# Start of a fused three-branch kernel: transfers on two queues, value weights waited for apart, clears later, three extra products on TensorE

**Profiler page.** How to read it: one execution, slowest core, us unless ns; L and a number is a source line. 1 busy time by engine, 2 the same in 40 slices (tenths; PEclk the granted TensorE clock), 3 DMA queues, 4 the chain that set the end, 5 groups by cost and what they waited for, 6 DMA issues and landing times.

```text
span 745.7 us, 13482 instructions
## 1 busy us (share of the span) xinstructions
PE 678.1 (91%) x4407; PEld 525.3 (70%) x4407; DVE 490.8 (66%) x1176; ACT 404.5 (54%) x837; POOL 125.9 (17%) x199
## 2 busy tenths in 40 slices
PE   2899899989989979899898888888999999999996
PEld 1677778768777755675576555545788888888896
DVE  3576566586667746556654674675478788778886
ACT  1465645655646545114211465366477878778775
POOL 5102300320220121322222730530100000000000
PEclk9999989999999998899999899899799999999999
DMA  2200200020052000000000000000061211121110
GB/s 76 85 2 4 71 11 4 14 67 0 4 154 67 2 1 0 2 2 1 0 2 10 1 1 2 0 0 0 5 155 44 72 43 56 56 56 34 31 32 8
DMA packets 25590, 21.89 MB, mean 29 GB/s; under 512 B 3766, under 2 KB 19516, under 8 KB 25551
## 3 DMA queue, kind: packets, MB, share of 16 engines
q1 hardware_dynamic: 25423, 21.23, 10.0%
q0 software_dynamic: 128, 0.16, 0.1%
HBM read 19.94 MB, written 1.28 MB: 28 GB/s over the span
## 4 chain that ended last, share of the span: by engine, by line
PE 75%; DVE 10%; issue 6%; DVEq 3%; ACT 3%; SPq 1%; POOL 1%; POOLq 0%; DMA 0%; ACTq 0%
PE ps L1130 14%; PE ps L1139 13%; PE ps L649 7%; PE ps L698 5%; PE ps L902 3%; PE ps L752 3%; PE ps L919 3%; PE ps L1031 3%; PE ps L897 2%; PE ps L1062 2%; PE ps L941 2%; PE ps L729 2%; PE ps L885 2%; PE ps L1076 2%; PE ps L781 1%
## 5 line engine op out<-in xcount | busy, mean ns | idle before, releaser
L1868 ACT ACTIVATE hid<-ps,vcol_f 128x512 f32<-128x512 f32 (+1 forms) x160 | 107.2, 675 | 43.1 <-PE ps L1130 43.1
L1626 DVE TENSOR_TENSOR hid_l<-hid,hid_h 128x512 fp32r<-128x512 f32 (+1 forms) x160 | 103.2, 648 | 35.7 <-ACT hid_h L1870 32.4
L1870 ACT ACTIVATE hid_h<-ps,vcol_f 128x512 fp32r<-128x512 f32 (+1 forms) x120 | 80.6, 672 | 0.0
L1678 ACT ACTIVATE prob<-ps,nmax 128x512 f32<-128x512 f32 x64 | 44.0, 687 | 53.8 <-DVE nmax L1190 51.6
L698 PE MATMUL ps<-v_tok,probT 128*128 128x128 f32 x512 | 71.8, 286 | 0.7 <-DVE seq L1205 0.4
L698 PEld LDWEIGHTS ps<-v_tok,probT 128*128 128x128 f32 x512 | 66.3, 202 | 3.0 <-issue 2.9
L1130 PE MATMUL ps<-y_h,w_h 128*128 (+2 forms) x160 | 61.2, 383 | 0.0
L1130 PE MATMUL ps<-y_l,w_h 128*128 (+2 forms) x160 | 61.2, 382 | 0.0
L1130 PE MATMUL ps<-y_h,w_l 128*128 (+2 forms) x160 | 61.1, 382 | 0.0
L1139 PE MATMUL ps<-hid_h,w_l 128*128 128x512 f32 (+1 forms) x160 | 59.7, 373 | 0.0
L1139 PE MATMUL ps<-hid_l,w_h 128*128 128x512 f32 (+1 forms) x160 | 59.5, 372 | 0.0
(11 more groups left out here) (281 smaller groups left out, 1413.0 us busy)
## 6 DMA issues: line engine op xcount, KB each, us to landing
gate_b<-gimg_d SPq DMA_DIRECT2D x32, 256.0 KB, 3.2
w<-in_L_txt_W SPq DMA_DIRECT2D x8, 256.0 KB, 2.8
w_raw<-in_L_ffn_W SPq DMA_DIRECT2D x8, 256.0 KB, 3.8
w_e<-in_L_ffn_W SPq DMA_DIRECT2D x8, 256.0 KB, 4.7
gate_b<-gtxt_d SPq DMA_DIRECT2D x8, 154.0 KB, 2.9
x_in<-in_x SPq DMA_DIRECT2D x4, 256.0 KB, 3.9
out<-seq SPq DMA_DIRECT2D x4, 256.0 KB
w_k<-in_L_txt_Wk SPq DMA_DIRECT2D x4, 64.0 KB, 2.0
```

Source lines behind the costliest of these rows:

```text
L1626: dve.tensor_tensor(hid_l[:, e % 2, f, 0:width], hid[:, n % 4, 0:width], hid_h[:, e % 2, f, 0:width].bitcast(F32), ALU.subtract).then_inc( ...
L1678: act.activation(prob[:, n % 2, :], ps[:, n % 2, :], ACT.Exp, bias=nmax[:, n:n + 1], accum_out=psum_e[:, n:n + 1]).then_inc(S["prob_ready" ...
L1868: op = act.activation(hid[:, n % 4, 0:width], ps[:, n % 4, 0:width], ACT.Gelu_apprx_tanh, bias=bias)
L1870: op = act.activation(hid_h[:, e % 2, f, 0:width], ps[:, n % 4, 0:width], ACT.Gelu_apprx_tanh, bias=bias)
```

**Starting point.**

- median of 3 runs: 747.14 us (745.32 to 747.43)
- profiled execution, its own time: 747.42 us
- its span: 745.7 us
- TensorE busy (PE): 678.1 us, 91%
- VectorE (DVE) / ScalarE (ACT) / GpSimd (POOL) busy: 490.8 / 404.5 / 125.9 us
- share of the last-ending chain on PE: 75%
- mean granted TensorE clock: 0.958

**Reference program.**

```python
proj = lambda f, w: jnp.einsum('blc,cd->bld', f, w)
qkv_ecg_intra = _attn(proj(ecg, w1), proj(ecg, w2), proj(ecg, w3), scale)   # w1, w2: 64x8, w3: 64x64
qkv_ecg_inter = _attn(proj(ecg, w4), proj(pcg, w5), proj(pcg, w6), scale)
...
x = item_emb[item_seq] + pos_emb[None, :s, :]        # text, padding mask from mask_BS_f1_0
...
h = h + _L0_attn_ref(_layernorm(h, axis=-1), ...)
h = h + _L0_ffn_ref(_layernorm(h, axis=-1), ...)
```

**Modification.** The four transfers of key weights and those of the padding row, the position rows and the first feed-forward bias move from SyncE's program to the head of ScalarE's. The value weights get a semaphore of their own, which TensorE waits for just ahead of the loop; DVE waits for eight transfers in place of twelve. GpSimd clears `ones` and `sT` after the last constant has been announced. TensorE runs one 128x512 fp32 product, which nothing reads, ahead of turning the first input, and two after it.

```diff
-            for name, chan, a in tokk:
-                sp.dma_start(w_qk_in[chan:D:2, 1, a, :], A[f"L0_tok_{name}"]).then_inc(S["qk_weights"], 16)
             for name, chan, a in tokv:
-                sp.dma_start(w_tv[chan:D:2, CH * a:CH * (a + 1)], A[f"L0_tok_{name}"]).then_inc(S["qk_weights"], 16)
+                sp.dma_start(w_tv[chan:D:2, CH * a:CH * (a + 1)], A[f"L0_tok_{name}"]).then_inc(S["v_weights"], 16)
...
-            param(vrow[VEC["b1"]:VEC["b1"] + LAYERS * KT, :], A["L0_txt_b1"].rearrange("l (j p) -> (l j) p", p=P))
-            param(pos[:, :], A["L0_txt_pos_emb"][0:TXT, :])
-            param(padrow[:, :, :], A["mask_BS_f1_0"].partition_broadcast(TXT))
...
-            pool.memset(ones[:, :], 1.0)
             pool.memset(causal01[:, :], 1.0)
-            pool.memset(sT[:, :, :], 0.0)
             pool.drain()
...
             pool.drain().then_inc(S["const_pool"], 1)
+            pool.memset(ones[:, :], 1.0)
+            pool.memset(sT[:, :, :], 0.0)
+            pool.drain()
...
+            def keep_warm(k):
+
+                for _ in range(k):
+                    pe.matmul(ps[:, 6, :], ident[:, :], ident[:, :].unsqueeze(1).broadcast_to([P, TT, P]), start=True, stop=True)
+
             pe.wait_ge(S["const_pool"], 2)
+            keep_warm(1)
             tok_turn_x(0)
+            keep_warm(2)
             pe.wait_ge(S["qk_repeated"], 1)
             tok_project_qk(0)
...
             pe.wait_ge(S["setup_done"], 1)
+            pe.wait_ge(S["v_weights"], 16 * 4)
...
-            dve.wait_ge(S["qk_weights"], 16 * 12)
+            dve.wait_ge(S["qk_weights"], 16 * 8)
...
+            tokk = [("w2", 0, 0), ("w5", 1, 1), ("w8", 1, 2), ("w11", 0, 3)]
+            act.wait_ge(S["const_pool"], 1)
+            for name, chan, a in tokk:
+                act.dma_start(w_qk_in[chan:D:2, 1, a, :], A[f"L0_tok_{name}"]).then_inc(S["qk_weights"], 16)
+            act.dma_start(padrow[:, :, :], A["mask_BS_f1_0"].partition_broadcast(TXT)).then_inc(S["params"], 16)
+            act.dma_start(pos[:, :], A["L0_txt_pos_emb"][0:TXT, :]).then_inc(S["params"], 16)
+            act.dma_start(vrow[VEC["b1"]:VEC["b1"] + LAYERS * KT, :], A["L0_txt_b1"].rearrange("l (j p) -> (l j) p", p=P)).then_inc(S["params"], 16)
             tok_xT(0)
```

More of the change, by code:

```diff
@@ L286, in fusion_kernel @@
         S = {}
-        for n in ("""const_pool x_loaded qk_weights qk_repeated qk_high params txt_ids txt_embed params_later setup_psum setup_done
+        for n in ("""const_pool x_loaded qk_weights v_weights qk_repeated qk_high params txt_ids txt_embed params_later setup_psum setup_done
                   proj_full xT_ready q_ready k_ready va_ready vb_ready
@@ L333, in _ @@
             tokw = [("w1", 0, 0), ("w4", 0, 1), ("w7", 1, 2), ("w10", 1, 3)]
-            tokk = [("w2", 0, 0), ("w5", 1, 1), ("w8", 1, 2), ("w11", 0, 3)]
             tokv = [("w3", 0, 0), ("w6", 1, 1), ("w9", 1, 2), ("w12", 0, 3)]
```

**Effect.** Run time stayed within half a per cent, down by 0.31%.

| | before | after |
|---|---|---|
| median of 14 runs | 745.71 us (743.65 to 747.43) | 743.80 us (741.48 to 744.97) |
| ratio | | 0.9969, 95% interval 0.9957 to 0.9981 |
| profiled execution | 747.42 us, span 745.7 | 742.39 us, span 740.6 |
| first projection, start and end | 11.92, 15.70 us | 9.30, 11.18 us |
| value projection of the first turn, start | 19.09 us | 16.46 us |

The change makes the kernel faster by 2.3 us (745.71 x 0.0031), with an interval of 1.4 to 3.2 us. The two profiled executions differ by 5.0 us, because that of before lies near the top of its runs and that of after near the bottom. So the traces show where work stands, and the runs show what it is worth.

The account below looks back on a forecast made before the run. The prediction took the kernel to be a single chain until the loop starts, then bound by a nearly always busy TensorE. Its sum was 747.1 - 4.2 - 0.8 = 742.1 us, range 738.5 to 746.0.

Parts of the forecast that it names:

- faster by over 0.3%: Whole kernel: the case that the change makes it faster by over 0.3%, given a chance of 0.82.
- TensorE stood waiting for twelve transfers where eight were used: Start: TensorE idles 6.92 us before the first projection, as DVE waits for twelve weight transfers but uses eight.
- the three products bring the clock up before the projection: Setup: the clock rises in the products, so the first projection takes 1.9 us and ends at 11.5, not 15.7.
- this lead of the projection, 4.2 us, passes on to the loop: Setup to loop: the first projection ends 4.2 us sooner, and what the start gains should reach the end.
- should be ready by then: Setup: parameters and constants, released from 2.9 us of issues and 1.8 us of clears, are ready by the projection's end.
- keeps its length: Setup on DVE: the work from first projection to values still takes 3.4 us.
- moving the clears releases 1.8 us of GpSimd's time: Setup on GpSimd: the constants are released from 1.8 us of clears.
- The 0.8 us added for the clock in the value projection: First turn: value projection still takes 3.78 us, now and then 1.9; 0.8 us of gain counted for that.

**Why the prediction was right and where it missed.**

The prediction gave 742.1 us, a range of 738.5 to 746.0, and faster by over 0.3% as the likeliest case. Measured were 743.8 us, and a ratio of 0.9969, which is just over 0.3%, with an interval (0.9957 to 0.9981) that reaches to both sides of it. The side and the range held. The gain forecast from 747.1 us was 5.0 us, the gain measured 2.3 us (1.4 to 3.2), so the sum was twice too large.

The main cause of the measured outcome is the four key transfers that go out on ScalarE's queue beside SyncE's, with DVE no longer waiting for value weights. They take the wait for weights and SyncE's late parameters out of the chain that starts the loop. With this alone the value projection of the first turn started at 15.66 instead of 19.09 us, and the kernel's ratio was 0.9965 (0.9947 to 0.9982), which is the gain of the whole change within the intervals. The first projection ended at 10.3 us there, and DVE waited for GpSimd's last constant until 13.4 us, so nothing that ends the projection still sooner could have started the loop sooner. The four moved issues and the separate wait weren't timed apart.

**That TensorE stood waiting for twelve transfers where eight were used** was right. In the trace after, DVE had the query and key weights at 5.9 us instead of 11.2.

**That the three products bring the clock up before the projection** was right in mechanism and size: the projection was forecast to end at 11.5 us and ended at 11.18, with 1.88 us instead of 3.78. The page "TensorE: Matmul & The Clock Gate" of the Trainium skill (What's actually happening) says that a busy TensorE goes from 1.2 to 2.4 GHz; the halved duration agrees with it.

**That this lead of the projection, 4.2 us, passes on to the loop** was the step that failed. I wrote that the constants "should be ready by then" and that what follows on DVE "keeps its length". Neither held. The projection ended 4.5 us sooner, but the value projection followed it after 5.28 us instead of 3.39, and so came 2.63 us sooner, not 4.2: the term was too large by 1.6 us. Of the 1.9 us that were added, 1.2 are DVE's operation on the padding row, which took 1.50 instead of 0.31 us beside the moved clears. The other 0.7 lie around the wait for GpSimd: DVE had finished with the projection at 12.60 us and stood idle for 0.50 us, until GpSimd's last constant came at 13.0. With the products taken out, the projection ended at 11.4 us, 0.25 us later, the value projection started at 16.29 us, and the ratio was 0.9961 (0.9944 to 0.9979), no worse than with them. With the products alone in the kernel before, the ratio was 1.0008 (0.9986 to 1.0030), where the setup still waited for the padding row's transfer until about 15.8 us. That wait was gone in the kernel after: SyncE's last small parameter was issued by 10.05 instead of 13.76 us, 3.7 us sooner, where the prediction counted 2.9.

**That moving the clears releases 1.8 us of GpSimd's time** was wrong. GpSimd idled 1.76 us in the place where they had stood. The last gather was issued at 8.5 us and a gather's transfer takes 2.5 us to land in the trace before, so the drain ahead of the selections probably waits for it; that reason is argued, not tested. The clears had been filling this wait. In their new place they ran beside DVE's work on the padding row. With the clears back in the old place that operation took 0.31 us again, and the value projection started at 15.64 instead of 16.46 us, with a ratio of 0.9953 (0.9935 to 0.9970). So the moved clears cost 0.8 us in the trace.

**The 0.8 us added for the clock in the value projection** did not come about in full: that projection took 3.44 instead of 3.78 us. The pair of profiled executions shows more, a lead that grows from 2.6 to 9.2 us over two turns and falls to 5.0 by the end. The step of 3.0 us at the third turn needs no change of the program: a second trace of the unchanged kernel agreed with the first to 0.01 us at the second turn's start, then had the clock back sooner, and was 3.1 us ahead at the third turn. For the step of 3.6 us in the first turn this isn't shown, as both traces of the unchanged kernel took 65.87 us from the first value projection to the second, and the kernel after 62.32. But the products don't bring it each time: with them and the clears back in the old place the same stretch took 66.05 us, with the products alone 65.87, and without them 63.98. Fourteen executions of the kernel after lie between 741.5 and 745.0 us. Over the runs, the gain of 2.3 us (1.4 to 3.2) agrees with the shift of the loop's start alone: 2.6 us at the value projection, 3.0 us at the first score.

The prediction also started from the three runs known then, whose median, 747.14 us, was 1.4 us above that of 14 runs. That the time was met within 1.7 us is in part luck: by the medians the gain was forecast 3.1 us too large (5.0 against 1.9), and the starting time was 1.4 us too high, which made up for nearly half of it.

What stays open is whether the earlier rise of the clock brings anything below 1 us; the runs can't tell such a share from zero.

**What to carry to other kernels.**

Before crediting a shorter step, list every engine that its successor waits for and when each would be ready: the second latest is the bound of the gain. Here it was GpSimd, whose last constant came at 13.0 us, 0.4 us after DVE was done with the projection, so ending the projection still sooner would have brought nothing. Split the transfers that open a kernel over two issuing engines and wait only for those that the first step reads; four moved issues and one separate wait gave the whole gain here. Work that fills a wait can cost nothing where it stands and something where it is moved to, here 0.8 us.

Where the clock of TensorE falls in each turn of a loop, one execution's trace can't price a change of a few microseconds. Find the first place where the two traces differ by a step and the instructions before it don't, and trust the shift ahead of it and the median over many runs.

**What the runs showed of the hardware.**

The clock's return isn't fixed by the program. In two executions of one kernel whose second turns began within 0.01 us of each other, at 84.96 and 84.95 us, the granted clock stood at 0.50 of 2.4 GHz (1.2 GHz) from 94 to 99 us in one and at 1.00 in the other, after the same idle stretch of TensorE (1.76 and 1.75 us), and the third turns began 3.1 us apart. The Trainium skill, page "TensorE: Matmul & The Clock Gate" (What's actually happening), says that the window in which the clock's monitor looks at activity is "free-running" and "doesn't reset when your kernel starts"; the two traces agree with it.

The length of one idle stretch doesn't tell by itself whether the clock has fallen. With the three products alone in the kernel before, TensorE was idle for 3.71 us ahead of the projection, which then took 1.98 us, near its 1.88 at the high level. In the second turn of the kernel before, 1.76 us of idleness stood ahead of a stretch at 0.50.

A stretch that reads 1.00 at the head of a trace need not be at 2.4 GHz. In the trace of the kernel before, the granted clock reads 1.00 from the start, while the value projection took 3.78 us there and 1.89 us in the second turn. The duration of a known product is the surer sign.

A clear on GpSimd can hold up DVE and lose nothing itself. DVE's operation on the 77x308 padding row took 0.31 us alone and 1.50 us beside GpSimd's clears of `ones` and `sT`, and ended 0.16 us after the last of them, while the clear of `sT` took 1.17 us beside it and 1.19 us without it. Not every DVE operation was held up: two small reductions and the copy out of PSUM that ran beside the clear of `ones` took 0.16, 0.15 and 0.20 us, against 0.15, 0.15 and 0.19 in the kernel before. The Trainium skill's page "GPSIMD Engine Reference" (1. Specifications) says that GpSimd's SBUF interfaces are shared with VectorE; the trace agrees for the operation on the padding row, and it shows that here DVE was the one to wait.
